# A ring of six expert chunks, and another order for combination, router and output layer

## The edit

- `ys` becomes a ring of six chunks instead of four. ScalarE's chunks 4 and 5 wait for no combination, chunks 6 and 7 wait for the first.
- VectorE does combination 1 behind the split of the maxima, together with 2 and 3, and no longer ahead of the convolution.
- TensorE transposes the combined rows one step of `scores_T` later. The router comes behind `values` 0, and the output layer behind `scores_T` 2.
- ScalarE copies the high part of the combined rows between exponentials 2 and 3, behind the high part of `u`; VectorE makes the low part of `u` first. The squares `sq` keep their place in ScalarE's order.
- `w_q` takes the space of `xres`, and `ones_f` space in `work`.

```diff
+YS_CHUNKS = 6
-        ys = carve(4, 2, D)
+        ys_first, ys_more = carve(4, 2, D), sb("ys_more", [P, YS_CHUNKS - 4, 2, D])
+        ys = [ys_first[:, e] if e < 4 else ys_more[:, e - 4] for e in range(YS_CHUNKS)]
...
@@ ScalarE @@
-                wait(act, "comb_step", 16 * m + max(0, 4 * ((e - 4) // 2) + 4))
+                wait(act, "comb_step", 16 * m + (4 if e >= YS_CHUNKS else 0))
...
                     exp_chunk(b, 0)
                     exp_chunk(b, 1)
-                if M2:
-                    ...
-                    copy(flat(cT_hi), e_bank[1], "cT_hi_ready")
...
                     copy(flat(u_hi[:, o]), flat(u), "u_hi_ready")
                 if A:
                     exp_chunk(b, 2)
+                if M2:
+                    wait(act, "cT_mm", m2 + 1)
+                    wait(act, "dn_mm", m2)
+                    wait(act, "hT_lo_ready", m2)
+                    copy(flat(cT_hi), e_bank[1], "cT_hi_ready")
+                if A:
                     exp_chunk(b, 3)
                 if M2:
                     wait(act, "ow_mm", m2 + 1)
...
@@ VectorE @@
                     maxima(b, 3)
                     maxima(b, 4)
-                if M2:
-                    combine(b, p, 1)
                 if M1:
                     wait(dve, "z_ready", m1 + 1)
...
                 if M2:
+                    combine(b, p, 1)
                     combine(b, p, 2)
                     combine(b, p, 3)
+                if M1:
+                    wait(dve, "u_ready", m1 + 1)
+                    lo_part(u_lo[:, o], flat(u), u_hi[:, o], "u_hi_ready", m1, "u_lo_ready")
                 if M2:
                     wait(dve, "dn_mm", m2)
                     lo_part(cT_lo, e_bank[1], cT_hi, "cT_hi_ready", m2, "cT_lo_ready")
-                if M1:
-                    ...
-                    lo_part(u_lo[:, o], ...)
...
@@ TensorE @@
                 if A:
                     scores_T(b, p, 0)
+                if A:
+                    scores_T(b, p, 1)
                 if M2:
                     wait(pe, "comb_step", 16 * m2 + 16)
                     wait(pe, "ys_ready", CHUNKS * m2 + 8)
                     transposes(e_bank[1], acc, "cT_mm")
                 if A:
-                    scores_T(b, p, 1)
                     values(b, p, 0)
+                if M1:
+                    ...   router of b-1, "rt_mm"
+                if A:
+                    scores_T(b, p, 2)
                 if M2:
                     ...   output layer of b-2, "ow_mm"
-                if A:
-                    scores_T(b, p, 2)
-                if M1:
-                    ...   router of b-1
                 if A:
                     values(b, p, 1)
                     scores_T(b, p, 3)
```

More of the change, by code:

```diff
@@ L104, in build @@
         w_late = work[:, WORK_COLS - (W_COLS - EARLY):WORK_COLS]
+        ones_f = work[:, 3 * T:3 * T + P]
         key_m, qry_m, key_pen = (work[0:B, n * T:(n + 1) * T] for n in range(3))
-        w_q = sb("w_q", [P, NK * D])
         w_hi = sb("w_hi", [P, W_COLS], F32R)
@@ L115, in build @@
         ones_b = sb("ones_b", [P, P], BF16)
-        ones_f = sb("ones_f", [P, P])
         bias_rows = sb("bias_rows", [P, B_COLS], BF16)
@@ L175, in build @@
         xres = sb("xres", [P, NT, D])
+        w_q = xres.rearrange("p t d -> p (t d)")
         x1 = sb("x1", [P, 2, NT, D])
@@ L360, in body @@
                     wait(sp, "x1_ready", b)
+                    if isinstance(b, int) and b == 0:
+                        sp.wait_ge(S["early_lo"], 1)
                     sp.dma_start(xres, a["x_tok"][b]).then_inc(S["xres_in"], 16)
@@ L526, in ys_chunk @@
                 wait(act, "ex_mm", CHUNKS * m + e + 1)
-                wait(act, "comb_step", 16 * m + max(0, 4 * ((e - 4) // 2) + 4))
-                s.activation(ys[:, e % 4].rearrange("p a d -> p (a d)"), e_bank[e % 2],
+                wait(act, "comb_step", 16 * m + (4 if e >= YS_CHUNKS else 0))
+                s.activation(ys[e % YS_CHUNKS].rearrange("p a d -> p (a d)"), e_bank[e % 2],
                              ACT.Silu).then_inc(S["ys_ready"], 1)
@@ L577, in body @@
                     for q in range(NT):
-                        s.activation(acc[:, q], ys[:, q, 0], ACT.Identity, bias=zero_c[:, 0:1],
+                        s.activation(acc[:, q], ys[q][:, 0], ACT.Identity, bias=zero_c[:, 0:1],
                                      scale=rw[:, p, q, 0:1]).then_inc(S["comb_step"], 1)
@@ L643, in body @@
                     exp_chunk(b, 1)
-                if M2:
-                    wait(act, "cT_mm", m2 + 1)
-                    wait(act, "dn_mm", m2)
-                    wait(act, "hT_lo_ready", m2)
-                    copy(flat(cT_hi), e_bank[1], "cT_hi_ready")
                 if isinstance(b, int) and b == -1:
@@ L764, in combine @@
                         done = 16 * m + 4 * pair + 2 * k + q
-                        src = ys[:, (2 * pair + q) % 4, k]
+                        src = ys[(2 * pair + q) % YS_CHUNKS][:, k]
                         weight = rw[:, p, q, 2 * pair + k:2 * pair + k + 1]
@@ L914, in body @@
                     lo_part(cT_lo, e_bank[1], cT_hi, "cT_hi_ready", m2, "cT_lo_ready")
-                if M1:
-                    wait(dve, "u_ready", m1 + 1)
-                    lo_part(u_lo[:, o], flat(u), u_hi[:, o], "u_hi_ready", m1, "u_lo_ready")
                 if L1:
@@ L1198, in body @@
                 if A:
-                    scores_T(b, p, 1)
                     values(b, p, 0)
+                if M1:
+                    wait(pe, "u_lo_ready", m1 + 1)
+                    wait(pe, "x1_ready", m1 + 1)
+                    if A:
+                        wait(pe, "mT_ready", b + 1)
+                    for q in range(NT):
+                        at = g_bank[1][:, q * NE:(q + 1) * NE]
+                        for k in range(NK):
+                            mm3(at, u_hi[:, o, k, q * P:(q + 1) * P], u_lo[:, o, k, q * P:(q + 1) * P],
+                                w_k(w_hi, "router")[:, k], w_k(w_lo, "router")[:, k], k == 0, False)
+                        last = bias(at, B_ROUTER, NE)
+                    last.then_inc(S["rt_mm"], 1)
+                if A:
+                    scores_T(b, p, 2)
                 if M2:
```

## What the kernel has to compute

```python
x = x + xattn(layernorm(x), ctx)          # 16 heads, 4 key/value heads, rope, key mask
f = layernorm(x)
# --- the feed-forward part, on f ---
xc = silu(causal_conv3(f) @ pw_w + pw_b)
x1 = f + xc
logits = x1 @ router_w + router_b
rw = softmax over the top 2 of 8 logits, 0 elsewhere
ye = silu(einsum('bsd,eod->bseo', x1, expert_w) + expert_b)   # all eight experts
combined = einsum('bse,bseo->bso', rw, ye)
h = rmsnorm(x1 + combined @ out_w + out_b) * norm_w
y = x + h + gelu(h @ down + down_b) @ up + up_b
```

## Where the time went without the edit

| | before |
|---|---|
| median of 3 runs | 840.46 us (837.17 to 840.58) |
| profiled execution: time, span | 836.9 us, 835.1 us |
| mean granted TensorE clock, share of full | 0.932 |
| TensorE busy (matmul) | 687.9 us, 82% of the span |
| VectorE busy | 506.6 us, 61% |
| ScalarE busy | 456.2 us, 55% |
| GpSimd busy | 258.8 us, 31% |
| chain of waits, by engine | PE 45%, issue 15%, DVE 12%, POOL 11%, ACT 8%, DMA 5% |

### Its profile

One profiled execution on the slowest core, in us unless ns is written; L12 is line 12 of the kernel. 1 busy time (PEld: TensorE's weight loads), 2 busy tenths in 40 slices (PEclk: granted clock), 3 DMA queues, 4 the chain that ended last, 5 costly groups with the idle time before them and its releaser, 6 DMA issues.

```text
span 835.1 us, 13839 instructions
## 1 busy us (share of the span) xinstructions
PE 687.9 (82%) x4226; PEld 476.2 (57%) x4226; DVE 506.6 (61%) x1092; ACT 456.2 (55%) x727; POOL 258.8 (31%) x435
## 2 busy tenths in 40 slices
PE   3447589998979898999889798979889997978684
PEld 2312446574756575666657575656656574655553
DVE  5354738476767758574757576675847475653431
ACT  1314264756566565657565665656574656565432
POOL 4220232423325142414243241424152423212211
PEclk9558589999999999999999999999999999999886
DMA  6540313131221213131312212131313031000000
GB/s 180 122 95 18 53 35 53 35 56 45 39 63 31 43 42 52 33 65 34 63 36 44 55 32 49 36 48 46 53 33 65 9 54 22 27 2 13 0 13 13
DMA packets 49074, 37.76 MB, mean 45 GB/s; under 512 B 7856, under 2 KB 40016, under 8 KB 48912
## 3 DMA queue, kind: packets, MB, share of 16 engines
q1 hardware_dynamic: 48224, 36.95, 20.6%
q10 hardware_dynamic: 816, 0.39, 0.4%
HBM read 16.98 MB, written 4.21 MB: 25 GB/s over the span
## 4 chain that ended last, share of the span: by engine, by line
PE 45%; issue 15%; DVE 12%; POOL 11%; ACT 8%; DMA 5%; SPq 2%; ACTq 1%; POOLq 1%; DVEq 0%
PE e L975 8%; PE e L977 7%; PE e L976 7%; DVE mx L753 5%; DMA q_stack<-mT 4%; PE sc L1010 4%; PE e L980 4%; PE sc L1027 3%; PE g L1042 3%; DVE work L894 2%; ACT work L536 2%; POOL work L507 2%; POOL hot L498 2%; PE g L986 2%; PE e L1210 2%
## 5 line engine op out<-in xcount | busy, mean ns | idle before, releaser
L753 DVE TENSOR_REDUCE mx<-sc 128x4 f32<-128x1024 f32 x128 | 152.9, 1218 | 20.1 <-PE sc L1010 19.8
L529 ACT ACTIVATE work<-e 128x512 f32<-128x512 f32 x128 | 74.5, 594 | 109.5 <-PE e L980 109.5
L536 ACT ACTIVATE work<-sc 128x1024 f32<-128x1024 f32 x128 | 124.2, 1027 | 16.1 <-PE sc L1027 15.8
L975 PE MATMUL e<-w_hi,u_hi 128*128 128x512 f32 x256 | 113.2, 442 | 0.0
L1010 PE MATMUL sc<-k_stack,q_stack 97*128 97x256 bf16 x512 | 79.3, 285 | 35.8 <-DVE mx L753 35.7
L977 PE MATMUL e<-w_hi,u_lo 128*128 128x512 f32 x256 | 103.6, 405 | 0.0
L976 PE MATMUL e<-w_lo,u_hi 128*128 128x512 f32 x256 | 102.9, 402 | 0.0
L769 DVE SCALAR_TENSOR_TENSOR work<-work,rw 128x256 f32<-128x256 f32 x224 | 93.8, 482 | 12.1 <-ACT work L529 6.9
L1027 PE MATMUL sc<-q_stack,k_stack 100*128 100x512 bf16 x256 | 72.1, 396 | 31.9 <-DMA q_stack<-mT 20.8
L1010 PEld LDWEIGHTS sc<-k_stack,q_stack 97*128 97x128 bf16 x512 | 49.9, 102 | 56.9 <-DVE mx L753 43.2
L1042 PE MATMUL g<-work,v_aug 128*32 128x512 f32 x512 | 69.9, 618 | 2.9 <-ACT work L536 2.8
(11 more groups left out here) (180 smaller groups left out, 1590.3 us busy)
## 6 DMA issues: line engine op xcount, KB each, us to landing
q_stack<-qk_t SPq DMA_DIRECT2D x186, 64.0 KB
xin<-in_x_tok SPq DMA_DIRECT2D x16, 256.0 KB, 3.0
ctxin<-in_ctx_T SPq DMA_DIRECT2D x16, 256.0 KB, 3.0
xres<-in_x_tok SPq DMA_DIRECT2D x16, 256.0 KB, 3.9
out_y<-work SPq DMA_DIRECT2D x16, 256.0 KB, 2.0
k_stack<-qk_t SPq DMA_DIRECT2D x96, 32.0 KB
work<-in_w_experts SPq DMA_DIRECT2D x1, 2048.0 KB, 9.5
rope_q<-in_rope_q SPq DMA_DIRECT2D x1, 512.0 KB, 4.5
```

The source lines that it names most:

```text
L529: s.activation(ys[:, e % 4].rearrange("p a d -> p (a d)"), e_bank[e % 2], ACT.Silu).then_inc(S["ys_ready"], 1)
L536: s.activation(probs[:, r % 2, 2 * (c % 2):2 * (c % 2) + 2].rearrange("p g n -> p (g n)"), sc[c % 2], ACT.Exp).then_inc(S["exp_ready"], 1)
L753: v.tensor_reduce(mx[:, q, R * g:R * g + R], sc[(c + 1) % 2].rearrange("p (r n) -> p r n", r=R), axis=AX.X, op=ALU.max).then_inc(S["max_re ...
L975: t.matmul(dst, l_hi, r_hi, start=start, stop=False)
```

## Measured

The kernel now needs 7.3% more time.

The changed kernel takes 901.26 us (median of 4 runs, 898.34 to 902.28), the kernel before 840.41 us. The ratio is 1.0728, with a 95% interval of 1.0691 to 1.0766. The direction was forecast; the loss is 61 us and not 35, and the time lies outside the range.

The account below looks back on a forecast made before the run. The prediction took TensorE to set the pace in a steady step, with short waits for VectorE and ScalarE. A loss of 2.5 us in each of 14 steps, 35 us on 840.5 us, gave 875 us, range 862 to 883.

Parts of the forecast that it names:

- Nothing is gained ahead of the split of the maxima: Before the convolution: combination 1 leaves, but VectorE already idles 0.84 us for ScalarE's tap, so convolution and later maxima stay put.
- About 2.6 us a step by the order: Ahead of the output layer: transposes about 0.4 exposed, scores_T 2 0.68, router 1.60 us; exponentials 4 and 5 start 2.6 us later.
- The earlier router does not help, and ScalarE and VectorE pass the delay on: Second pass: router's maximum waits behind h for the squares, exponential 6 behind the tanh; values 3 and next step move equally.
- 2.5 us in each of 14 steps, 35 us in all: Whole loop: each of the 14 steps with attention and experts gets 2.5 us longer, 35 us on 840.5 us.

## Review

### Why the forecast had the direction and the mechanism, and missed the size

**What cost the time.** The output layer was moved behind the router and one more step of `scores_T`, while ScalarE's and VectorE's orders still put what waits for it ahead of what TensorE needs next; and TensorE's clock, with waits where work had stood, fell more often. A step got 3.97 us longer: about 2.7 us by the order alone and 1.3 us with the clock. With only this order put into the kernel before, it took 898.35 us (ratio 1.066); with only this order taken out of the changed kernel, 843.45 us (ratio 1.0028, interval 0.9996 to 1.0060). The 61.4 us between the two spans are made up so:

| stretch | us |
|---|---|
| up to the transposes of the maxima of `b` = 2 | 0.9 |
| 13 steps, 49.45 - 45.48 = 3.97 us each | 51.6 |
| from there to the squares in step 15 (14.51 against 10.44 us) | 4.1 |
| from those squares to the squares of step 16, which has no attention (42.79 against 38.05 us) | 4.7 |
| the rest | 0.1 |

**"Nothing is gained ahead of the split of the maxima": right.** The forecast said that the convolution waits for ScalarE and not for combination 1. It stayed at its place within 0.03 us while VectorE's idle time ahead of it grew from 0.84 to 2.42 us, and ring and late combination without the new order left the time as it was.

**"About 2.6 us a step by the order": right in size.** Transposes 0.4, one step of scores 0.68, router 1.60 us were read from the rows before. In the changed kernel's step that begins its second pass at 448.77 us, the stretch from `scores_T` 0 to the output layer takes 8.38 us (448.77 to 457.15), against 4.25 before (424.41 to 428.66): of the 4.13 us more, 0.67 are one step of scores, 1.68 the router and 0.45 the transposes, and 1.33 are the clock's, as said below. And with eight unused transposes in TensorE's wait ahead of `scores_T` 1, the one step that was granted the full clock throughout took 48.15 us, which is 2.67 us more than the mean step before.

**"The earlier router does not help, and ScalarE and VectorE pass the delay on": right, with one link missing.** The forecast named ScalarE's order (squares ahead of exponential 4, tanh ahead of exponential 6) and VectorE's (router's maxima behind h, which waits for the squares). It overlooked that `values` 2 write over the router's logits and so wait for the maxima's indexes themselves. That makes two locks. With ScalarE's order alone changed (squares behind exponential 5, tanh behind exponential 7) the kernel took 900.9 us, and TensorE idled 1.92 us ahead of `values` 2. With VectorE's alone changed (router's maxima and indexes ahead of h) it took 891.8 us, and `values` 3 still started 5.94 us behind the squares. With both changed it took 863.7 us, 37.6 us less than the changed kernel, with TensorE's new order left as it was.

**"2.5 us in each of 14 steps, 35 us in all": the step that failed.** Measured are 3.97 us in each of 13 steps, 4.1 up to the squares of the 14th, and 4.7 behind it. Two terms were left out.

- The clock. The forecast priced every matmul at the durations of the trace before, where the clock in the second pass was full in all 13 steps. The transposes of the combined rows had filled a wait for an exponential; moved behind the wait, they left TensorE idle 0.77 us in place of 0.33 there, on top of a wait for a DMA ahead of it (1.20 us, and 0.96 before), and in 7 of 13 steps the granted clock was half for what followed. In one such step the transposes and the values behind them took 2.86 us from start to start of what follows (451.94 to 454.80 us), and 1.53 us at full clock in the kernel with the eight unused transposes (450.42 to 451.95 us). A mean step takes 49.45 us, one at full clock 48.15 us: 1.3 us a step, some 17 us in 13 steps. Eight transposes of the identity put into the wait in each of 14 steps, work that nothing uses, brought 901.3 down to 886.5 us, so the part in the second pass is shown and not only argued.

  That is not the whole of the clock's part: 12 of the 19 falls in the changed kernel are outside the second pass, where the kernel before has 4 and the one with only this order taken out has 7, though TensorE's wait for the last maxima is as long after as before (2.04 and 2.03 us); with the wait filled there are still 11.

  The Trainium skill, "TensorE: Matmul & The Clock Gate", section "What's actually happening", says that the throttled rate is the default and that activity releases it; the traces agree for the second pass, where the falls come behind waits and go when the wait is filled. By the Trainium skill, "TensorE: Matmul & The Clock Gate", section "Terms", a stretch at half clock costs half its length; the 5.03 us at half clock in a mean step of the changed kernel would then cost an estimated 2.5 us, and measured are 1.3 against the step at full clock. A wait can take up a part: in the step with the 2.86 us above, expert chunk 7 ran at half clock (granted clock 0.58 from 441.00 to 445.00 us), yet the transposes of the maxima stand 3.15 us behind its start, in place of 2.77, as the 0.91 us that TensorE had waited for the maxima there are gone.
- The end. The forecast counted only steps with attention. In step 16 the output layer also stands behind the router, which has to wait 0.52 us for the low part of u, and the squares are preceded by 7.22 us of idle in place of 2.32. The clock has a part here too: from 841.01 to 847.84 us it was at half (granted clock 0.50), so the router took 2.63 us (840.92 to 843.55) where one at full clock takes 1.60, and from the start of the output layer to the squares it took 4.70 us (843.55 to 848.25) in place of 2.78 (784.14 to 786.92). Before, the clock was at half from 779.20 to 782.61 us, ahead of the output layer. From the squares of step 15 to those of step 16 the loss is 4.7 us.

The two lines of step 16, after and before:

```profile
848.25 0.38 ACT L672 ACTIVATE work<-e 128x256 f32<-128x256 f32 x1 [7.22 <-PE e L984]
```

```profile
786.92 0.39 ACT L667 ACTIVATE work<-e 128x256 f32<-128x256 f32 x1 [2.32 <-PE e L980]
```

The transposes of the maxima in the step judged above, after and before:

```profile
444.85 0.39 PE L1181 MATMUL g<-ident_b,mx_t 128*128 128x128 bf16 x2
```

```profile
420.81 0.28 PE L1177 MATMUL g<-ident_b,mx_t 128*128 128x128 bf16 x2 [0.91 <-DVE mx_t L907]
```

Why the clock falls in some steps and not in others with the same order, and why it falls more often outside the second pass as well, is open: no run was made on it.

### What to carry to other kernels

When a product is moved later on one engine, look up what waits for it on every in-order engine and move that too, together with whatever reads a buffer that is soon written over: one order left in place can keep nearly the whole loss. Small work that stands in a wait of TensorE can be worth more than its duration; moving it out costs its own time, and may cost the clock of what follows. Price steps without the main stage, at the end of a pipeline, by themselves.

### What the runs showed of the hardware

- TensorE's granted clock fell to half (1.2 GHz) where no single wait of TensorE in the step had been longer than 2.04 us (ahead of the second pass 1.20, 0.77 and 0.31 us), and useless matmuls in one of them kept it at 2.4 GHz through the second pass in all 13 steps, with 14.7 us less in all. Outside the second pass it still fell.
- GpSimd's addition of 128 x 512 fp32 took 1.43 us (median of 16) in the kernel before and 2.64 us in the one that differs from it by the ring and by VectorE's combination 1 behind the split of the maxima, where twelve VectorE instructions with two inputs in SBUF follow each other beside it (before, eight). The Trainium skill, "SBUF — State Buffer", section "Who interferes with whom", says that a VectorE instruction with two inputs in SBUF contends with a GpSimd instruction that reads SBUF; these rows agree. It cost no time here (843.45 against 840.75 us, ratio 1.0028, its interval holds 1): ScalarE waited for the sum's result once in that kernel, 0.4 us.
